# A two-layer graph network on one core: one of two mask builds moved from VectorE to ScalarE, and a new order of work in the node stage and at phase ends

**Profiler page.** How to read it: one execution, slowest core, us unless ns; L and a number is a source line. 1 busy time by engine, 2 the same in 40 slices (tenths; PEclk the granted TensorE clock), 3 DMA queues, 4 the chain that set the end, 5 groups by cost and what they waited for, 6 DMA issues and landing times.

```text
span 5087.4 us, 77868 instructions
## 1 busy us (share of the span) xinstructions
PE 4449.5 (87%) x24436; PEld 3379.5 (66%) x24436; DVE 3800.6 (75%) x9001; ACT 610.6 (12%) x1592; POOL 3759.0 (74%) x3477
## 2 busy tenths in 40 slices
PE   6888888988899899598999989999798999899986
PEld 5777777877788888365666666666465666566654
DVE  6565656555656556588888889898589998999996
ACT  1121212111221111000000010000000000000000
POOL 7777777776777776377777778775477777777774
PEclk9555556555555656799999999999799999999997
DMA  4565656555555567445555555555345555555553
GB/s 87 68 79 73 77 76 83 70 77 73 80 67 80 77 68 121 102 109 120 122 116 118 125 125 119 115 127 147 100 108 119 119 119 116 121 116 124 117 119 69
DMA packets 602845, 514.88 MB, mean 101 GB/s; under 512 B 328689, under 2 KB 511666, under 8 KB 602018
## 3 DMA queue, kind: packets, MB, share of 16 engines
q1 hardware_dynamic: 491586, 340.56, 30.9%
q0 software_dynamic: 110944, 170.63, 23.3%
HBM read 449.97 MB, written 60.89 MB: 100 GB/s over the span
## 4 chain that ended last, share of the span: by engine, by line
POOL 23%; PE 17%; issue 9%; DVE 7%; DMA 2%; ACT 1%; SPq 0%; POOLq 0%; DVEq 0%
POOL b_ring L1392 20%; PE b_ps L1568 10%; POOL b_x_ring L1402 3%; PE b_ps L1585 3%; DVE b_acc L2187 1%; DVE b_ring L2200 1%; DVE b_hot L1936 1%; DMA b_agg<-b_agg_tab 1%; PE b_ps L1447 1%; DVE b_a_sb L2028 1%; PE b_ps L1630 1%; DVE b_a_sb L2026 1%; PE b_ps L1432 1%; PE b_ps L1425 0%; PE b_ps L1440 0%
## 5 line engine op out<-in xcount | busy, mean ns | idle before, releaser
L1392 POOL DMA_INDIRECT b_ring<-b_m_tab,b_src_idx x1568 | 1886.2, 1203 | 656.2 <-issue 565.8
L1568 PE MATMUL b_ps<-b_a_sb,b_m_sb 128*96 128x512 bf16 x8232 | 1923.0, 386 | 167.7 <-DVE b_acc L2187 89.6
L1372 POOL DMA_INDIRECT b_ring<-x_rows,b_src_idx x1563 | 1500.0, 960 | 509.4 <-issue 478.3
L1568 PEld LDWEIGHTS b_ps<-b_a_sb,b_m_sb 128*96 128x96 bf16 x8232 | 1003.7, 125 | 889.2 <-DVE b_acc L2187 128.9
L2187 DVE TENSOR_TENSOR b_acc<-b_ps,b_acc 96x512 f32<-96x512 f32 x1316 | 899.2, 683 | 167.8 <-PE b_ps L1568 110.8
L1472 PEld LDWEIGHTS b_ps<-b_w2a_sb,b_hT 97*128 97x128 f32 x3126 | 649.6, 304 | 383.2 <-issue 258.9
L1472 PE MATMUL b_ps<-b_w2a_sb,b_hT 97*128 97x96 f32 x3126 | 720.7, 401 | 204.1 <-ACT b_hT L1780 105.6
L1483 PE MATMUL b_ps<-b_ring,b_hot 128*128 128x96 f32 x3126 | 691.7, 391 | 2.1 <-issue 1.1
L1483 PEld LDWEIGHTS b_ps<-b_ring,b_hot 128*128 128x128 f32 x3126 | 651.6, 304 | 3.1 <-issue 1.7
L2200 DVE SCALAR_TENSOR_TENSOR b_ring<-b_ring,b_keep_b 128x96 f32<-128x96 f32 x1456 | 461.5, 317 | 87.9 <-DMA b_ring<-b_m_tab,b_src_idx 49.4
L1402 POOL DMA_INDIRECT b_x_ring<-b_m_tab,b_x_idx x336 | 371.5, 1106 | 102.5 <-issue 102.5
(11 more groups left out here) (179 smaller groups left out, 3725.4 us busy)
## 6 DMA issues: line engine op xcount, KB each, us to landing
b_low_in<-b_low_tab SPq DMA_DIRECT2D x336, 512.0 KB
b_ea_sb<-b_ea SPq DMA_DIRECT2D x112, 256.0 KB
b_ring<-b_m_tab,b_src_idx POOLq DMA_INDIRECT x1568
b_ring<-x_rows,b_src_idx POOLq DMA_INDIRECT x1563
b_agg<-b_agg_tab SPq DMA_DIRECT2D x42, 336.0 KB
b_m_tab<-b_m_out SPq DMA_DIRECT2D x28, 504.0 KB
b_agg_tab<-b_rows_out SPq DMA_DIRECT2D x224, 48.0 KB
b_m_tab<-b_m_sb SPq DMA_DIRECT2D x28, 336.0 KB, 3.7
```

What stands on the lines that cost most here:

```text
L1372: pool.indirect_dma_start(ring[:, s, t, :], None, x_rows, bass.IndirectOffsetOnAxis(src_idx[:, s, t:t + 1], 0)).then_inc(gathered0[s][t // ...
L1392: pool.indirect_dma_start(ring[:, u, t, :], None, m_tab[ph - 1], bass.IndirectOffsetOnAxis(src_idx[:, u, t:t + 1], 0)).then_inc(gathered1[ ...
L1568: mm = nc.tensor.matmul(ps_cell[cell_bank(cell)][0:D, :].rearrange("p (s n) -> p s n", s=ND), m3_sb[:, j, part3, :], a_sb[:, g % ABUF, h, ...
```

**Timings so far.**

| what | before |
|---|---|
| measured, median of 3 | 5091.73 us (5052.39 to 5120.97) |
| profiled execution, its own time / its span | 5089.39 us / 5087.4 us |
| busy of the span: PE, DVE, POOL, ACT | 87%, 75%, 74%, 12% |
| 2500 to 3000 us (phase 1), busy PE / DVE / ACT / POOL | 455.69 / 440.47 / 44.14 / 397.86 us |
| 4500 to 5000 us (phase 2), busy PE / DVE / ACT / POOL | 454.21 / 460.21 / 33.16 / 396.73 us |
| granted TensorE clock in those two stretches | 0.96, 0.98 |
| gathers of phase 0 | 1563, 1500.0 us busy, 509.4 us idle before them, 478.3 of it "issue" |
| gathers of phases 1 and 2, main kind (L1392) | 1568, 1886.2 us busy, idle 656.2, 565.8 of it "issue", 90.1 the one wait between the phases, 0.3 a wait for PE |
| gathers of phases 1 and 2, left-over rows (L1402) | 336, 371.5 us busy, 102.5 idle, all "issue" |
| first gather of phase 1, last of phase 1, first and last of phase 2 (starts) | 2098, 3525.63, 3618.02, 5026.54 us |
| PE idle before node products of phase 1, 2150 to 3550 us | 23.0 us for DVE `node_new`, 12.7 for ACT `nodeT`, 15.2 for ACT `self_out` |
| PE idle between phases 1 and 2 | last cell matmul before 3558.4, first of the new phase at 3614.82 us |

**Reference program.**

```python
# phase 0 (layer 0)
h = relu(edge_attr @ W1.T + b1); w = h @ W2.T + b2
agg = segment_sum(w * x[src], dst)
x = layernorm(x + relu(x @ Ws.T + bs + agg @ Wn.T + bn))
# phases 1 and 2 (layer 1, twice the same form; l2norm after each, relu before the first)
def sage_pool_layer(x, src, dst, Wp, bp, Ws, Wn, b):
    m = relu(x @ Wp + bp)
    agg = segment_max(m[src], dst)      # -inf -> 0
    return x @ Ws + agg @ Wn + b
h = l2norm(relu(sage_pool_layer(x, ...1)))
h = l2norm(sage_pool_layer(h, ...2))
x = layernorm(x + h)
```

**Change tried.**

- The near mask is made on ScalarE by two activations, `Abs(low - (p + 1))` and `Relu(1 - that)`, in place of one VectorE comparison; the far mask stays on VectorE. `low_in` has three buffers in place of two.
- In phases 1 and 2, VectorE takes the second step of the node stage one part earlier and `x_hots` later; PE turns the new nodes before the last part of the cells of unit 4 and multiplies them after it. Unit 4's 9 cells are cut 2, 2, 2, 3.
- SyncE waits for the row stores before it queues the load of the sums. At the end of phase 0 the node loads come before the last row store, and stores of places, low lists and parts go behind the load of the sums; the mask lists of the next phase are loaded before the end.
- At the ends of phases 0 and 1 the 10 cells of the next phase's first unit run between the pieces of the last node stage (`begun_before` leaves them out later). In phase 0 `o` and `ms` of the last node stage use other PSUM banks.
- In phase 0 `full_places` comes after a batch's messages in place of before them.

```diff
 ABUF = 3
-LBUF = 2
...
 M3_PARTS = [0, 2 * C, 6 * C, 10 * C, 12 * C, NBLK]
 CELL_PARTS = [3, 3, 2, 2]
+LAST_PARTS = [2, 2, 2, 3]
...
 
-    at = u * sum(CELL_PARTS) + sum(CELL_PARTS[:part])
-    return range(at, min(at + CELL_PARTS[part], CELLS))
+    at = u * sum(CELL_PARTS) + sum((CELL_PARTS if u < U else LAST_PARTS)[:part])
...
+    def begun_before(J, u):
+
+        return is_int(J, 0) and u == 0
+
...
                         store_nodes(J - 1)
-                        store_parts(J - 1)
+                        if last:
+                            load_nodes(J)
+                        else:
+                            store_parts(J - 1)
...
+                if last and k == 3:
+                    sp.wait_ge(low_stored, 16 * ND)
+                    for g in range(LBUF):
+                        load_low(g)
...
+                if u == 2 and later:
+                    load_nodes(J - 1)
+                    sp.wait_ge(rows_stored, (J * K + base + 1) * 16 + 32)
+                    load_sums(J - 1)
...
-                if u == 2 and later:
-                    load_nodes(J - 1)
-                    load_sums(J - 1)
...
             def tail():
-                load_nodes(BNC - 1)
                 if ph == 0:
                     store_rows(BNB - 1, rows_out[:, 1, :])
                 else:
+                    load_nodes(BNC - 1)
                     if ph == 1:
                         sp.wait_ge(m3_stored, 16 * (node_base + BNC - 2) + 16)
                         next_parts(3)
-                        store_parts(BNC - 2)
                     for i in range(ND):
                         store_rows(BNB - ND + i, rows_x[:, i, :])
 
                 sp.wait_ge(rows_stored, (base + BNB) * 16 + 32)
                 load_sums(BNC - 1)
                 if ph == 0:
+                    store_places(NX - 2, (NX - 2) % 2)
+                    store_low(NX - 1)
                     store_places(NX - 1, (NX - 1) % 2)
+                if ph < 2:
+                    store_parts(BNC - 2)
                 store_nodes(BNC - 1)
+                if ph == 0:
+                    for g in range(LBUF, LBUF + 2):
+                        load_low(g)
                 if ph < 2:
                     store_parts(BNC - 1)
...
-
+            def dense(J, u, part, of=ph):
+
+                turn = (of - 1) * BT
                 unit = J * CELLS + turn * CELLS
                 for cell in cells_of(u, part):
                     if cell == CELLS - 1:
                         pe.wait_ge(cell_done, unit + (cell - 1))
                     elif cell >= 4:
...
-                            pe.wait_ge(m3_loaded[M3_PARTS.index(j)], 16 * ph)
+                            pe.wait_ge(m3_loaded[M3_PARTS.index(j)], 16 * of)
...
-                dense(J, u, 0)
+                parts = not begun_before(J, u)
+                if parts:
+                    dense(J, u, 0)
                 if u:
                     extract(n - 1, b - 1, u - 1)
                 elif later:
                     x_turn(J - 1)
-                dense(J, u, 1)
+                if parts:
+                    dense(J, u, 1)
                 if u:
                     hand_on(n - 1, (u - 1) % 2)
                 elif later:
                     x_turn_back(J - 1)
                 if u == U - 1 and later:
                     sums_turned(J - 1)
-                dense(J, u, 2)
+                if parts:
+                    dense(J, u, 2)
                 if u:
                     heads(n - 1, (u - 1) % 2)
                 elif later:
                     x_extract(J - 1)
-                dense(J, u, 3)
+                if u == U and later and ph == 1:
+                    pe.wait_ge(o_used, J + node_base)
+                    nodes_turned(J - 1)
+                if parts:
+                    dense(J, u, 3)
                 if u == 0 and later:
                     x_carry(J - 1, True)
                 if u == U - 1 and later:
                         pe.wait_ge(rows_copied, J + turn)
                     row(n, u % 2)
                 if u == U and later and ph == 1:
-                    pe.wait_ge(o_used, J + node_base)
-                    nodes_turned(J - 1)
                     nodes_used(J - 1)
 
...
                 else:
                     pe.wait_ge(comp_copied, NX)
+                if ph == 1:
+                    dense(0, 0, 0, ph + 1)
+                    dense(0, 0, 1, ph + 1)
                 sums_turned(BNC - 1)
                 sums_used(BNC - 1)
+                if ph == 0:
+                    dense(0, 0, 0, ph + 1)
+                if ph == 1:
+                    dense(0, 0, 2, ph + 1)
                 if ph < 2:
                     nodes_turned(BNC - 1)
                     nodes_used(BNC - 1)
+                    if ph == 0:
+                        dense(0, 0, 1, ph + 1)
+                        dense(0, 0, 2, ph + 1)
+                    dense(0, 0, 3, ph + 1)
                     products_copied(BNC - 1)
                 else:
                     pe.wait_ge(o_used, BNC + node_base)
...
+            def near_mask(g):
+
+                n = len(chunk_cells(g)) * P
+                to = a_sb[:, g % ABUF, 0, :, 0:n]
+                act.wait_ge(low_loaded[g % LBUF], 16 * (g // LBUF + 1))
+                if g >= ABUF:
+                    act.wait_ge(cell_ready, cells_through(g - ABUF))
+                nc.scalar.activation(to, low_in[:, g % LBUF, :, 0:n], ACT.Abs, bias=minus_low[:, 0:1]).then_inc(distance_ready, 1)
+                act.wait_ge(distance_ready, g + 1)
+                nc.scalar.activation(to, to, ACT.Relu, bias=one_col[:, 0:1], scale=-1.0).then_inc(near_made, 1)
+
+            def near_masks(J, u, part, of=ph):
+
+                turn = (of - 1) * BT
+                for p in unit_chunks_done(u, part):
+                    g = (J + turn) * CHUNKS + p + ABUF
+                    if g < 2 * BT * CHUNKS:
+                        near_mask(g)
+
...
+                if not begun_before(J, u):
+                    near_masks(J, u, 0)
+                if u == U and later:
+                    first_root(J - 1)
                 if u:
                     copy_held(n - 1)
                 elif later:
-                    x_rows(J - 1)
+                    x_turned_back(J - 1)
                 if u == U - 1 and later:
                     sums_turned(J - 1)
-                if u == U and later:
-                    first_root(J - 1)
+                if not begun_before(J, u):
+                    near_masks(J, u, 1)
                 if u:
                     copy_heads(n - 1)
+                elif later:
+                    x_ends(J - 1)
                 if u < U:
+                    if not begun_before(J, u):
+                        near_masks(J, u, 2)
                     copy_row(n)
-                if u == U and later:
-                    if ph == 2:
-                        second_root(J - 1)
-                    else:
-                        nodes_turned(J - 1)
-                        nodes_used(J - 1)
+                elif later and ph == 2:
+                    second_root(J - 1)
+                    near_masks(J, u, 2)
+                elif later:
+                    nodes_turned(J - 1)
+                    near_masks(J, u, 2)
+                    nodes_used(J - 1)
+                else:
+                    near_masks(J, u, 2)
+                if not begun_before(J, u):
+                    near_masks(J, u, 3)
 
...
                 else:
                     nodes_turned(BNC - 1)
                     nodes_used(BNC - 1)
+                    if ph == 0:
+                        for g in range(2, ABUF):
+                            near_mask(g)
+                    for part in range(len(CELL_PARTS)):
+                        near_masks(0, 0, part, ph + 1)
             if ph == 0:
                 for g in range(B_NG):
                     relu(0, g)
...
+        def far_mask(g):
 
             n = len(chunk_cells(g)) * P
             dve.wait_ge(low_loaded[g % LBUF], 16 * (g // LBUF + 1))
             if g >= ABUF:
                 dve.wait_ge(cell_ready, cells_through(g - ABUF))
-            v.tensor_scalar(a_sb[:, g % ABUF, 0, :, 0:n], low_in[:, g % LBUF, :, 0:n], near_row[:, 0:1], None, ALU.is_equal
-                            ).then_inc(near_made, 1)
             v.tensor_scalar(a_sb[:, g % ABUF, 1, :, 0:n], low_in[:, g % LBUF, :, 0:n], far_row[:, 0:1], None, ALU.is_equal
                             ).then_inc(far_made, 1)
 
...
-                    if not is_int(d, 0):
-                        full_places(d - 1, 1 - s)
                     find_doubles(d, J * K + (U + k // 2), s, J * (16 * ND // 2) + 16 * (k // 4 + 1))
...
                     message(J, k, b, 3)
+                if k % 2 == 0 and not is_int(d, 0):
+                    full_places(d - 1, 1 - s)
                 if later and k == K_STORE:
...
-            def cells(J, u, part):
-
+            def cells(J, u, part, of=ph):
+
+                turn = (of - 1) * BT
```

(92 more changed lines are left out.)

23 lines of the change are left out of this document (10 added, 13 removed).

**Outcome.** The kernel now needs 4.1% less time.

The changed kernel takes 4877.48 us, the median of 4 runs (4854.26 to 4896.0), against 5083.86 us for the kernel before on the same chip (5052.39 to 5120.97). The ratio is 0.9589, with a 95% interval of 0.9509 to 0.9669: faster by 4.1%. A second measurement on another chip gave 0.9588 (0.9532 to 0.9643). Some executions of a kernel are slower as a whole at a lower granted clock, and the ratios here leave them out, so that two of the experiments' ratios, 0.9352 and 0.9819, rest on two executions each. The profiled execution took 4896.0 us, its span is 4894.2 us.

What follows compares the result with a forecast made beforehand. Gathers were taken as the limit of phases 1 and 2, PE at about 93 us a turn as the next. Savings of 70 + 73 us in turns and about 25 and 10 at phase ends made 180 off: 4910 us, range 4845 to 4985.

Steps and rivals of the forecast that it cites:

- the gathers run without a real wait: Phases 1 and 2: each gather 0.95 us plus 0.30 of issue, stretched by mask pairs to 102 us a turn.
- the 102 read off the gathers: Phase 1 before: 14 turns of gathers last about 1430 us, taken as 102 us a turn.
- 70 were forecast: Phase 1: a turn falls from 102 to 97 us, 70 us off the phase.
- the forecast of 73 us: Phase 2: a turn falls from 100.7 to 95.5 us, 73 us off the phase.
- forecast to fall to 94 us a turn: Phases 1 and 2: with 13 gathers a turn stretched less, POOL falls to about 94 us a turn.
- VectorE's 120 us a phase: Phases 1 and 2: without the near masks VectorE is freed of some 120 us a phase.
- The forecast turns, 97 and 95.5 us: Turns of phases 1 and 2 after the change, against 102 and 100.7 us before.
- PE's 93 us plus some of its waits: Phases 1 and 2: PE cannot go below 93 us a turn and keeps some waits for maxima and node stage.
- The price of one mask to a gather, 0.66 us: Phases 1 and 2: 13 gathers a turn, stretched about 1.3 us by mask pairs, are stretched about 0.66 instead.
- 25 and 10 us were forecast: Phase ends: earlier stores, loads and cells return about 25 us after phase 0; hidden cells about 10 between phases 1 and 2.
- Late near masks, the case against: Dependent activations come late; PE stands 3 us at near masks: half of 364 chunks gives about 5455 us, a quarter about 5185.
- The bound of 2.4 us for one: ScalarE: four times the 512-column copy (594 ns) bounds an activation at 2.4 us; two, 13 times, make 62 us a turn.

Runs made afterwards that it cites:

- 0.9352: Changed kernel with the running maximum left out in the fourth cell of each chunk (12 cells of 49); ratio 0.9352 (0.9305 to 0.9398) to the kernel before.

**Why the prediction was right in time and wrong in what paced the kernel.**

The forecast was 4910 us (4845 to 4985), faster by more than 2% with a chance of 0.87; 4877.48 us came, a ratio of 0.9589.

**The main cause.** In phases 1 and 2 two streams had nearly the same length: the chain of PE and VectorE over the cells (the products with the masks and the maxima over them), and GpSimd's gathers. The near masks, 261 us of VectorE time, lengthened both, and taking them off VectorE shortened both. With the near mask back on VectorE and all else as changed the kernel took 5050.48 us, a ratio of 0.9892: the move carries about 3.1% of the 4.1%, the new order 1.1%. The chain of PE and VectorE is the one that set the pace: with as much VectorE time added by a second maximum, which left the gathers at 1108 ns in the mean, the ratio went from 0.959 to 0.9864, turns from 97 and 96 to 102 and 101 us. And leaving out some 169 us of gathers gave the kernel before only 0.6% (0.9937) and the changed kernel nothing clear of its interval (0.9576 against 0.9588). Yet the gathers had to fall too: with 140 more gathers, about 175 us, the changed kernel went back to 0.9819, and with the near mask back the gathers alone took 102.8 us a turn, as long as the turn.

Not all of the mask's share is waiting. With the near mask back on VectorE, 11 turns of phase 1 took 1137.1 us, PE busy for 1044.5 of it at a granted clock of 0.96; as changed they took 1065.8 us, 1012.5 busy at 0.99, with the same 5853 PE instructions. So of 6.5 us a turn 3.6 were idle time and 2.9 were clock. The idle time that went was for the maxima (51.6 to 36.9 us), for the gathered rows that VectorE scales and compares (20.6 to 2.5) and for `node_new` (6.0 to none). Why the clock was higher was not isolated.

**The prediction said that the gathers run without a real wait and so are the limit, with PE the next one: this is the step that failed.** Running without a wait does not make a stream the limit when it may run ahead of those who use its rows, here (by the kernel's waits) by up to a turn. The trace before said so: in phase 1 the last gather ended at 3527.9 us, while PE's cells went on to 3558 and the transposes of the left-over rows, which need the last gathers, began at 3568.56. From one start of these transposes to the next a turn was 104.7 us in phase 1, not the 102 read off the gathers; that is why phase 1 gave 103 us where 70 were forecast. In phase 2, where the last gather ended 8 us before the transposes that needed it, the forecast of 73 us stands against 64. The gathers themselves, forecast to fall to 94 us a turn, fell to 96.3 and 95.6 (first start to last end of each phase over 14), and in phase 2 they may have held the turn back a little: with 6 us of gathers a turn left out it was 1.5 us shorter in the kernel before and 1.7 in the changed one.

**VectorE's 120 us a phase were counted as room, not as a term.** They were the term. A second maximum in the last cell of each chunk adds about 9 us a turn (13 times 684 ns), and the turn grew by 5: every us of VectorE is worth 0.5 to 0.6 us of the turn here, although VectorE is busy only 87% of the time after and PE 94%. PE waits for a bank that VectorE has not yet read (89.4 us in the profile after), and VectorE for a product (182.4 us), in turn.

**Why the time came out right all the same.** The forecast turns, 97 and 95.5 us, were bounded by PE's 93 us plus some of its waits: a near bound, but the 93 was PE's busy share taken of the gathers' turn of 102, and it was taken as fixed. Over 11 turns PE was busy 95.0 us a turn before and 92.0 after in phase 1, 91.6 and 90.2 in phase 2. That turns of 96.8 and 96.0 came out is in part luck: the start of phase 1 was taken 2.7 us a turn too low (102 for 104.7), and in the total of 193 us between the two profiles, against 180, phase 1's turns gave 33 us more than forecast, those of phase 2 9 less, and phase 0 took 8.7 back. The price of one mask to a gather, 0.66 us, was also right (31 far masks between 2600 and 2850 us held gathers up by 0.66 us in the mean), but it did not decide the time.

**The ends of the phases.** 25 and 10 us were forecast, 30.3 and 7.1 came, from one profile each; a second profile of the changed kernel makes it 29.3 and 2.7. At the end of phase 0 it is the sums' wait, 26.29 to 6.33 us, and the masks' wait of 15.93 us that is gone. The time up to that end varied by 24 us between the two profiles of the changed kernel. The new order also took out waits of PE in the turns: with the near mask back but the new order kept, 11 turns of phase 1 had 6.0 us of waits for `node_new` and none for `nodeT`, after 21.1 and 11.7 in the kernel before, and yet a turn was only 0.9 us shorter (103.4 after 104.3), as the waits for VectorE's maxima and rows grew from 50.0 to 72.2.

**Late near masks, the case against, did not come.** The fear was that PE would stand 3 us at every second or fourth chunk of masks. In 1200 us of phase 1 PE shows no wait for a mask. Two activations of 2.0 us, 12 times a turn, and two of 0.7 for the short chunk are some 50 us of ScalarE in a turn of 97, and masks are made three chunks ahead. The bound of 2.4 us for one was near enough.

**A figure of the table before the prediction is off:** the first gather of phase 1 starts at 2100.01 us, not 2098; it changes the gathers' turn by 0.1 us.

**What to carry to other kernels.**

Of a stream that never waits, ask whether it can run ahead, and compare the end of its last item with the moment when that item is used; lengthening and shortening it by a fixed amount, each alone, tells at small cost whether it sets the pace. When two streams have nearly the same length, only a change that shortens both pays in full, and an experiment that changes both at once does not tell them apart. Work on VectorE next to a full PE is worth time even at under 90% busy, so moving it to an idle ScalarE can pay at over five times the price (4.0 us against 0.74 for one mask here).

**What the runs showed of the hardware.**

**VectorE's masks and one-hot rows, made from SBUF into SBUF, hold up indirect gathers; its maxima, which read PSUM, do not.** Timelines of the kernel before around 2641 us, GpSimd and VectorE (start, duration):

```profile
2639.98 0.95 POOL L1392 DMA_INDIRECT b_ring<-b_m_tab,b_src_idx  x1 [0.30 <-issue]
2641.23 1.57 POOL L1392 DMA_INDIRECT b_ring<-b_m_tab,b_src_idx  x1 [0.30 <-issue]
```

```profile
2640.31 0.67 DVE L2200 SCALAR_TENSOR_TENSOR b_ring<-b_ring,b_keep_b 128x96 f32<-128x96 f32 x2
2640.90 1.08 DVE L1936 TENSOR_TENSOR b_hot<-b_iota,b_end_rel 128x896 f32<-128x896 f32 x1
2641.90 0.68 DVE L2187 TENSOR_TENSOR b_acc<-b_ps,b_acc 96x512 f32<-96x512 f32 x1
```

The second gather, 0.95 us otherwise, starts while VectorE writes the one-hot rows (two inputs in SBUF) and ends 0.82 us after that operation; the maximum that reads PSUM runs beside it and costs nothing. From 2300 to 2900 us no gather beside PSUM-reading operations alone took over 1.0 us, unless a mask started before its end. But not each operation within SBUF holds a gather up: the first gather above took 0.95 us beside the short ones (128x96, 0.32 us each) that scale and compare the gathered rows, and these have two inputs in SBUF as well. The order of the starts counts too: from 2300 to 2900 us, 46 gathers that were under way when a one-hot of 128x896 began, with no mask beside them, took 1.00 us at most, while the 17 that began in its first 0.7 us ended 0.81 to 0.83 us after it. A gather beside the 1.76 us one-hot of the left-over rows took 1.85 us, and ended 0.82 us after it as well. Between 2600 and 3000 us of the changed kernel, 42 gathers lay beside one of ScalarE's mask activations and beside no VectorE operation without a PSUM input; the longest took 0.95 us. The Trainium skill, page "SBUF — State Buffer", section "Who interferes with whom", has VectorE and GpSimd share one pair of SBUF ports, which an operation such as `tensor_scalar`, in a perf mode that uses both, takes for its whole length, while ScalarE never waits for anyone; for the masks (2.20 us for a gather beside a pair) and ScalarE this case's trace agrees. The same section infers that a `tensor_tensor` of two SBUF inputs does not stall the issue of a DMA; for an indirect gather the rows above show that it does, by 0.6 us (1.57 against 0.95).

**The price of such an operation hangs on when it comes.** From 2600 to 2850 us, the gathers that overlapped a pair of masks back to back were lengthened, over 0.945 us each, by 1.16 us per pair in the mean in the kernel before (28 pairs), by 1.24 with the near mask back (30), and by 0.42 in the run in which a quarter of the maxima was left out as well (31). The same masks; the order of the starts may be what decides it, but no run isolated that.

**After PE's longest waits the granted clock stood lower for a while.** In the kernel before PE waits 3.83 us for a maximum, once a turn in most of phase 1. PE's timeline at two of them, and the busy time by windows around the second (the granted clock is the third number from the end):

```profile
2353.37 2.79 PE L1568 MATMUL b_ps<-b_a_sb,b_m_sb 128*96 128x512 bf16 x6 [3.83 <-DVE b_acc L2187]
...
2356.32 3.34 PE L1585 MATMUL b_ps<-b_ring,b_hot 128*128 128x96 f32 x28
...
3500.35 2.79 PE L1568 MATMUL b_ps<-b_a_sb,b_m_sb 128*96 128x512 bf16 x6 [3.83 <-DVE b_acc L2187]
...
3503.31 6.26 PE L1585 MATMUL b_ps<-b_ring,b_hot 128*128 128x96 f32 x28
```

```profile
3485.00:3496.00 11.00, 11.00 (x56) 6.60 (x54) 9.54 (x20) 0.78 (x3) 8.77 (x8) 1.00 0.78 226
...
3500.35:3509.00 8.65, 8.65 (x34) 6.92 (x35) 6.64 (x17) 0.00 (x0) 6.82 (x7) 0.50 0.50 98
```

The six products took 2.79 us where six take 1.50 at a clock of 1.00, and after the second wait the 28 took 6.26 us in place of 3.3; 0.50 is 1.2 GHz of 2.4. The Trainium skill, page "TensorE: Matmul & The Clock Gate", section "What's actually happening", names the same two levels. From 2300 to 3550 us of the kernel before there were 12 such waits, and the six products behind each took 2.35 to 2.80 us; the dip reached far into the 28 behind them after two of the 12 (5.42 and 6.26 us). With the second maximum the waits were 3.88 to 3.96 us, the six took 1.62 to 2.12 us, and where the 28 behind them stand whole in one row they took 5.50 to 5.75. In the changed kernel, with waits of 3.17 to 4.65 us, the six took between 1.50, which is no dip, and 2.80. So part of what VectorE's load costs is clock: with the second maximum PE was busy for 1038.9 us of 11 turns of phase 1 at a granted clock of 0.97, in the changed kernel for 1012.5 us at 0.99, with the same 5853 instructions. What decides how long a dip lasts was not isolated.
